# Second stage of a two-stage transformer kernel: transposes, feed-forward product, shifted sum and input split placed elsewhere in their steps

### Which function is being tuned?

```python
def shift_tokens(t):
    a, s = jnp.split(t, 2, -1)
    s = jnp.pad(s, ((0, 0), (1, 0), (0, 0)))[:, :-1]
    return jnp.concatenate([a, s], -1)
...
for i in range(DEPTH):                                   # 6
    x = attn_layer(shift_tokens(x), Wqkv[i], q_scale[i], k_scale[i], Wo[i]) + x
    x = ffn_layer(shift_tokens(x), ln_g[i], ln_b[i], W1[i], b1[i], W2[i], b2[i]) + x
# attn_layer: q, k, v of 16 heads x 64; q, k = l2norm * scale, rotary with a position scale;
#             softmax over a window of 32 tokens back (blocks of 32); out @ Wo
# ffn_layer:  layernorm; a, gate = split(xn @ W1 + b1); (a * gelu(gate)) @ W2 + b2     (341 wide)
```

### What does the change do?

On TensorE the transposes of P go ahead of the scores, except in steps 5 to 7 of odd sequences (`behind`), where they stay after them; in step 5 the second feed-forward product goes ahead of P times V. On VectorE the shifted sum xs2 goes to the start of step 5, and in odd sequences to the end of step 4, between the copy of OO and the reciprocal of the exponentials' sums. On ScalarE the split of the next sequence's input moves from step 6 to the end of step 1, and the logarithm and exponential of the feed-forward norm in step 7 go behind the copy of the transposes and the squares. On GpSimd the low part of that split moves from step 6 to step 2.

```diff
--- before.py
+++ after.py
@@ -543,6 +543,18 @@
 
             attention0(pe, prepare, body, finish)
 
+            def turned(G, p, k0, k1):
+
+                if present(p, 4, k0, k1):
+                    pe.wait_ge(sc_ready, G - 3 + FIRST)
+                    pe.wait_ge(pt_ready, G - 4 + FIRST)
+                    for i in range(HPC):
+                        for t in range(TQ):
+                            k, at_key = TQ * i + t, KB * t
+                            last = nc.tensor.transpose(TT[:, k * P:(k + 1) * P],
+                                                       pp[:, p % 2, i, at_key:at_key + P], ident)
+                    last.then_inc(t_done, 1)
+
             def step(l, n, at, p, k0, k1, k2, k3, role, odd):
                 G = n * NCH + p
                 if k0:
@@ -560,6 +572,9 @@
                         last = mm(o, wh[:, c:c + P], xh[:, odd, :], start=False, stop=True)
                     last.then_inc(qk_done, 1)
 
+                behind = odd and k2 and p >= 5
+                if not behind:
+                    turned(G, p, k0, k1)
                 if present(p, 2, k0, k1):
                     par = p % 2
                     pe.wait_ge(max_ready, G - 2 + FIRST)
@@ -575,16 +590,8 @@
                                   start=True, stop=True)
                     last.then_inc(s_done, 1)
 
-                if present(p, 4, k0, k1):
-                    pe.wait_ge(sc_ready, G - 3 + FIRST)
-                    pe.wait_ge(pt_ready, G - 4 + FIRST)
-                    for i in range(HPC):
-                        for t in range(TQ):
-                            k, at_key = TQ * i + t, KB * t
-                            last = nc.tensor.transpose(TT[:, k * P:(k + 1) * P],
-                                                       pp[:, p % 2, i, at_key:at_key + P], ident)
-                    last.then_inc(t_done, 1)
-
+                if behind:
+                    turned(G, p, k0, k1)
                 if k1 and p == 5:
                     pe.wait_ge(xs2_ready, n + FIRST)
                     if k2:
@@ -628,25 +635,6 @@
                                   start=(c == 0), stop=(c == NCH - 1))
                     if p == 4:
                         last.then_inc(y_done, 1)
-                if present(p, 4, k0, k1):
-                    par, c = p % 2, (p - 4) % NCH
-                    pe.wait_ge(pt_ready, G - 3 + FIRST)
-                    pe.wait_ge(ptp_ready, G - 3 + FIRST)
-                    pe.wait_ge(aot_ready, G - 4 + FIRST)
-                    if p == 4:
-                        pe.wait_ge(v_ready, 4 * n + 2 + FIRST)
-                    if p == 0:
-                        pe.wait_ge(v_ready, 4 * n + FIRST)
-
-
-                    for i in range(HPC):
-                        mm(OO[i * HD:(i + 1) * HD, 0:KB], vs[:, 0, c, i, :], pt[:, par, i, 0, :],
-                           start=True, stop=False, skip_group_check=True)
-                    for i in range(HPC):
-                        last = mm(OO[i * HD:(i + 1) * HD, P:T], vs[:, 1, c, i, :], pt[:, par, i, 1, 0:P],
-                                  start=False, stop=True, skip_group_check=True)
-                    last.then_inc(pv_done, 1)
-
                 if k3 and p == 5:
                     if role is None or role == "last":
                         pe.wait_ge(w2_in, l * 16 + 16)
@@ -659,6 +647,25 @@
                         last = mm(FF[:, T:2 * T], wf[:, F_2 + j * P:F_2 + (j + 1) * P], fval[:, 1 - odd, j, :],
                                   start=(j == 0), stop=(j == FC - 1))
                     last.then_inc(w2_done, 1)
+                if present(p, 4, k0, k1):
+                    par, c = p % 2, (p - 4) % NCH
+                    pe.wait_ge(pt_ready, G - 3 + FIRST)
+                    pe.wait_ge(ptp_ready, G - 3 + FIRST)
+                    pe.wait_ge(aot_ready, G - 4 + FIRST)
+                    if p == 4:
+                        pe.wait_ge(v_ready, 4 * n + 2 + FIRST)
+                    if p == 0:
+                        pe.wait_ge(v_ready, 4 * n + FIRST)
+
+
+                    for i in range(HPC):
+                        mm(OO[i * HD:(i + 1) * HD, 0:KB], vs[:, 0, c, i, :], pt[:, par, i, 0, :],
+                           start=True, stop=False, skip_group_check=True)
+                    for i in range(HPC):
+                        last = mm(OO[i * HD:(i + 1) * HD, P:T], vs[:, 1, c, i, :], pt[:, par, i, 1, 0:P],
+                                  start=False, stop=True, skip_group_check=True)
+                    last.then_inc(pv_done, 1)
+
                 if k2 and p == 0:
                     up(n - 2, 0)
                 if role == "second" and p == 6:
@@ -818,6 +825,8 @@
                                                wa[:, W_SC + 2 * i:W_SC + 2 * i + 1], None, ALU.mult)
                     last.then_inc(tables_ready, 1)
                     dve.wait_ge(tables_ready, l + 1 + FIRST)
+                if k1 and p == 5 and not (odd and k2):
+                    shifted(n, at)
                 if present(p, 4, k0, k1):
 
                     dve.wait_ge(sc_ready, G - 3 + FIRST)
@@ -826,12 +835,6 @@
                     v.transpose(pt[P - WIN:P, p % 2, :, 0, P:KB], pp[0:WIN, p % 2, :, P:KB]).then_inc(ptp_ready, 1)
                 if k2 and 1 <= p <= 3:
                     value(n - 2, p - 1, odd, k3)
-                if k1 and p == 5:
-                    dve.wait_ge(y_done, n + FIRST)
-                    x = slot(stream, at[1])
-                    v.tensor_tensor(xs2[0:HD, :], YY[0:HD, 0:T], x[0:HD, :], ALU.add)
-                    v.tensor_tensor(xs2[HD:P, 1:T], YY[HD:P, 0:T - 1], x[HD:P, 0:T - 1], ALU.add)\
-                        .then_inc(xs2_ready, 1)
                 if k3 and p == 6:
                     if role is None or role == "last":
                         dve.wait_ge(w2_in, l * 16 + 16)
@@ -888,8 +891,18 @@
                     if c == 0 and k1:
                         dve.wait_ge(y_done, n - 1 + FIRST)
                     v.tensor_copy(aot[:, odd if p >= 4 else 1 - odd, c, :], OO[:, 0:T]).then_inc(aot_ready, 1)
+                if late and k1:
+                    shifted(n, at)
                 if late:
                     sums(G, p, k0, k1)
+
+            def shifted(n, at):
+
+                dve.wait_ge(y_done, n + FIRST)
+                x = slot(stream, at[1])
+                v.tensor_tensor(xs2[0:HD, :], YY[0:HD, 0:T], x[0:HD, :], ALU.add)
+                v.tensor_tensor(xs2[HD:P, 1:T], YY[HD:P, 0:T - 1], x[HD:P, 0:T - 1], ALU.add)\
+                    .then_inc(xs2_ready, 1)
 
             def sums(G, p, k0, k1):
 
@@ -1046,20 +1059,9 @@
                     act.wait_ge(n_done, G + FIRST)
                     act.wait_ge(rn_ready, G - 1 + FIRST)
                     a(lg[:, :], NV[:, 0:T + 4], ACT.Ln).then_inc(log2_ready, 1)
-                if k1 and p == 7:
-                    act.wait_ge(fvar_done, n + FIRST)
-                    a(logv[:, :], FF[:, T:2 * T], ACT.Ln, bias=eps[:, 0:1]).then_inc(flog_ready, 1)
                 if present(p, 1, k0, k1):
                     act.wait_ge(log2_ready, G + FIRST)
                     a(NV[:, 0:T + 4], lg[:, :], ACT.Exp, scale=-0.5).then_inc(rn_ready, 1)
-                if k1 and p == 7:
-                    act.wait_ge(flog_ready, n + FIRST)
-                    a(rstd[:, :], logv[:, :], ACT.Exp, scale=-0.5).then_inc(frstd_ready, 1)
-                if p == 6 and k0 and at[4] is not None:
-                    if k1:
-                        act.wait_ge(qk_done, n * NCH + FIRST)
-                        act.wait_ge(v_done, 4 * n + FIRST)
-                    shift(n + 1, 1 - odd, slot(stream, at[4]))
                 turn = odd and k2 and p == 3
                 if turn:
                     nc.scalar.preload_act_table_set("gelu_and_others")
@@ -1073,6 +1075,11 @@
                     act.wait_ge(qkx_ready, G + 1 + FIRST)
                     act.wait_ge(n_done, G + FIRST)
                     a(sq[:, :], QK[:, :], ACT.Square).then_inc(sq_ready, 1)
+                if k1 and p == 7:
+                    act.wait_ge(fvar_done, n + FIRST)
+                    a(logv[:, :], FF[:, T:2 * T], ACT.Ln, bias=eps[:, 0:1]).then_inc(flog_ready, 1)
+                    act.wait_ge(flog_ready, n + FIRST)
+                    a(rstd[:, :], logv[:, :], ACT.Exp, scale=-0.5).then_inc(frstd_ready, 1)
                 if k2 and p in (1, 2):
                     gate(n - 2, p, odd, k3)
                 if turn:
@@ -1083,6 +1090,11 @@
                     if odd and k2 and p == 4:
                         exponentials(G - 1, 3, k0, k1)
                     exponentials(G, p, k0, k1)
+                if p == 1 and k0 and at[4] is not None:
+                    if k1:
+                        act.wait_ge(qk_done, n * NCH + FIRST)
+                        act.wait_ge(v_done, 4 * n + FIRST)
+                    shift(n + 1, 1 - odd, slot(stream, at[4]))
                 if k1 and p == 5:
                     act.wait_ge(cen_done, n + FIRST)
```

(14 more changed lines are left out.)

### What did one profiled run look like?

One profiled execution on the slowest core, in us unless ns is written; L12 is line 12 of the kernel. 1 busy time (PEld: TensorE's weight loads), 2 busy tenths in 40 slices (PEclk: granted clock), 3 DMA queues, 4 the chain that ended last, 5 costly groups with the idle time before them and its releaser, 6 DMA issues.

```text
span 4729.5 us, 120507 instructions
## 1 busy us (share of the span) xinstructions
PE 4506.5 (95%) x33712; PEld 3517.7 (74%) x33712; DVE 3590.9 (76%) x14136; ACT 3450.1 (73%) x11475; POOL 3706.0 (78%) x5602
## 2 busy tenths in 40 slices
PE   8999799999999999999999999999999999999997
PEld 5666577777777777777777777777777777777775
DVE  5666478778778787778787777787777877788876
ACT  4555477777777777777777777778777777777775
POOL 4444488888878888878888888888888888888885
PEclk9999799999999999999999999999999999999999
DMA  1000000000000000000000000000000000000000
GB/s 72 0 0 0 2 13 2 2 2 2 9 17 2 2 2 2 10 17 2 2 2 2 9 17 2 2 2 2 9 17 2 2 2 2 11 2 2 2 2 19
DMA packets 8896, 31.39 MB, mean 7 GB/s; under 512 B 704, under 2 KB 5568, under 8 KB 7232
## 3 DMA queue, kind: packets, MB, share of 16 engines
q1 hardware_dynamic: 8256, 23.92, 1.4%
HBM read 21.82 MB, written 2.10 MB: 5 GB/s over the span
## 4 chain that ended last, share of the span: by engine, by line
PE 50%; POOL 24%; issue 14%; DVE 7%; ACT 4%; DVEq 1%; POOLq 0%; DMA 0%; ACTq 0%; SPq 0%
POOL pp L1185 8%; POOL qkr L1212 7%; PE TN L584 5%; PE TN L678 4%; PE QY L627 4%; DVE qkx L852 4%; PE OO L643 4%; POOL qks L1201 3%; PE SS L571 3%; PE QY L558 3%; PE FF L659 3%; PE TN L680 3%; PE OO L522 2%; PE TN L505 2%; PE QY L559 2%
## 5 line engine op out<-in xcount | busy, mean ns | idle before, releaser
L1125 ACT ACTIVATE pp<-pp,nb 128x128 f32<-128x128 f32 (+1 forms) x3072 | 1235.6, 404 | 454.2 <-DVE nb L929 454.2
L1201 POOL TENSOR_TENSOR qks<-qkx,sinw 128x512 f32<-128x512 f32 x768 | 980.7, 1277 | 646.0 <-DVE qkx L852 632.5
L1212 POOL TENSOR_TENSOR qkr<-qkc,qks 128x512 f32<-128x512 f32 x768 | 982.5, 1279 | 3.9
L929 DVE CUSTOM_DVE_ANT_0 pp<-SS,cst,rq 128x128 f32<-128x128 f32 (+1 forms) x3072 | 938.7, 361 | 19.3 <-PE TN L584 10.2
L1185 POOL TENSOR_SCALAR pp<-pp,rec 128x160 f32<-128x160 f32 (+1 forms) x2304 | 861.6, 392 | 0.0
L1070 ACT ACTIVATE pt<-TN 128x512 f32<-128x512 f32 x768 | 457.4, 596 | 361.3 <-PE TN L584 356.6
L851 DVE TENSOR_TENSOR qkc<-QY,cosw 128x512 f32<-128x512 f32 x768 | 528.6, 688 | 165.6 <-PE QY L560 148.5
L826 DVE STREAM_TRANSPOSE pt<-pp 32x64 f32<-32x64 f32 x768 | 182.8, 238 | 571.3 <-POOL pp L1185 567.6
L1125 ACT ACTIVATION_READ_ACCUMULATOR pp<-pp,nb 128x1 f32 x3072 | 577.6, 188 | 0.0
L852 DVE STREAM_SHUFFLE qkx<-QY 128x512 f32<-128x512 f32 x768 | 563.8, 734 | 0.0
L1075 ACT ACTIVATE sq<-QY 128x512 f32<-128x512 f32 x768 | 456.0, 594 | 137.7 <-DVE qkx L852 137.4
(11 more groups left out here) (154 smaller groups left out, 10751.8 us busy)
## 6 DMA issues: line engine op xcount, KB each, us to landing
wa<-in_attn_w SPq DMA_DIRECT2D x6, 1538.0 KB, 7.2
wf<-in_ffn_w SPq DMA_DIRECT2D x6, 512.0 KB, 3.7
wf<-in_ffn_w SPq DMA_DIRECT2D x6, 388.0 KB, 4.4
stream<-in_x SPq DMA_DIRECT2D x4, 512.0 KB, 12.3
out_y<-skip SPq DMA_DIRECT2D x4, 512.0 KB, 3.6
toep<-in_toeplitz SPq DMA_DIRECT2D x1, 1536.0 KB, 10.8
cst<-in_consts SPq DMA_DIRECT2D x1, 1296.5 KB, 7.5
wf<-in_ffn_w SPq DMA_DIRECT2D x6, 192.5 KB, 2.5
```

What stands on the lines that cost most here:

```text
L929: last = v.tensor_tensor_reduce(pp[:, par, i, lo:hi], SS[:, i, lo:hi], cst[:, C_LOCAL + lo:C_LOCAL + hi], rq[:, par, k:k + 1], BIG, ALU.ad ...
L1125: last = a(pp[:, par, i, lo:hi], pp[:, par, i, lo:hi], ACT.Exp, bias=nb[:, par, k:k + 1], scale=-1.0, accum_out=psum[:, par, k:k + 1])
L1201: g.tensor_tensor(qks[:, p % 2, :], qkx[:, p % 2, :], sinw[:, :], ALU.mult).then_inc(qks_ready, 1)
L1212: g.tensor_tensor(qkr[:, par, :], qkc[:, par, :], qks[:, par, :], ALU.add).then_inc(qkr_ready, 1)
```

### What were the times without the change?

| | |
|---|---|
| time, median of 3 runs | 4743.21 us (4741.79 to 4745.37) |
| time of the profiled execution | 4731.31 us |
| its span | 4729.5 us |
| busy TensorE matmul / weight load | 95% / 74% |
| busy GpSimd / VectorE / ScalarE | 78% / 76% / 73% |
| granted TensorE clock, mean | 0.984 of full speed |
| chain that ended last: TensorE / GpSimd / issue / VectorE / ScalarE | 50% / 24% / 14% / 7% / 4% |

### Did it help?

The kernel now needs 0.81% less time.

The changed kernel took 4705.78 us (median of 4 runs, 4700.23 to 4706.02) beside 4742.5 us for the kernel before (the three runs of the table above and a fourth); the ratio is 0.9919, with a 95% interval of 0.9903 to 0.9935. So it is faster by 0.8%, some 38 us.

A forecast was written before the change was run, and what follows sets the result against it. The prediction took TensorE to bound the second stage; 63 us of waits gone in steps 6 and 7 less 10 us lost in step 5 gave 53 us, so 4690 us, with a range of 4655 to 4735 us.

The forecast's parts named there:

- TensorE bounds the second stage: Whole second stage: TensorE is busy nearly throughout, so only its remaining idle time can be won, most of it before P times V.
- The waits of steps 6 and 7 go: P times V in steps 6 and 7: waits of 0.68, 0.38 and 0.25 us vanish, 1.31 us a pair, 63 us in all.
- The moved split helps in step 6 through ScalarE's copy: Step 6: the input split leaves ScalarE and GpSimd just ahead of the copy and normalisation; counted within the 63 us.
- the sum: Forecast total: 63 us gained in steps 6 and 7 less 10 us lost in step 5, 53 us.
- In step 5 the second product waits for GpSimd's product: Step 5: the second product, now first, makes TensorE wait for GpSimd's product, so step 5 gives nothing.
- the late reciprocal delays the normalisation by 0.8 us: Odd sequences: shifted sum ahead of the reciprocal makes normalisation and GpSimd's product slip some 0.8 us; step 5 lengthens up to 0.7 us.
- Most of that is taken back in step 6: Odd step 6: most of step 5's lengthening is recovered there, leaving a cost of perhaps 0.2 us a pair, 10 us in all.
- Early transposes cost nothing elsewhere: Steps outside 5 to 7: the prediction counted no cost for transposes ahead of the scores.

### Why was the prediction right in sign and range, and where it missed?

The measured time of 4705.78 us lies within the range of 4655 to 4735 us, and the change is faster, as forecast; the gain is about 38 us where 53 us were forecast. That the number came so near is in part luck: one gain was left out, one loss was put at a fifth of its size, and most of the gain that was counted came by another way than the one named.

**The main cause of the measured gain is the input split that left step 6, and on GpSimd, not on ScalarE.** Alone it took the kernel before to a ratio of 0.9930, which can't be told from the whole change's 0.9919; with it put back alone the changed kernel was slower than before, at 1.0087. The split's 1.37 us on GpSimd stood ahead of the normalisation of P in step 7, and the transposes of step 0 waited for that, as did VectorE, 1.14 us, with all that followed on it. Moved alone, it cut TensorE's wait before the transposes from 32.7 to 6.8 us, and steps 0 and 1 from 5.49 and 5.50 to 5.25 and 5.28 us. The halves on ScalarE and GpSimd were always moved together; that it is GpSimd's is read from the waits, not from a run with one half alone. In the middle of a layer the moved split alone gave 0.92 us a pair of sequences, more than the 0.48 us of the whole change; at the layers' edges it gave 4.3 us against 13.5, and outside the 96 sequences its run took 6.3 us longer than the kernel before, at a mean granted clock of 0.981 of full speed beside 0.984. What that cost was not isolated.

**The rest of the change gave and took about the same, and what it gave did not come from the early transposes.** With the whole change but P times V ahead of the second product and the reciprocal ahead of the shifted sum, as in the kernel before, the ratio was 0.9793, 1.4% below the moved split alone. Putting the second product ahead of P times V and the shifted sum ahead of the reciprocal took 1.3% of it away again. Those 1.4% lie in odd steps 5 to 7, which took 5.76, 4.47 and 4.48 us instead of 6.23, 4.84 and 5.06 with the moved split alone; there the transposes stay behind the scores. In even sequences, where they go ahead, the kernel was 0.12 us slower. What it has besides is the shifted sum gone from its old place in VectorE's step 5, and the logarithm and exponential behind the copy in step 7. The traces bear this out: TensorE no longer waits 0.52 us for the shifted sum in odd step 5, VectorE is 0.6 us less late in odd step 6, ScalarE is 0.81 us idle before the copy there where it had come straight from the split, and in step 7 the logarithm and exponential (0.46 and 0.41 us) no longer run just ahead of the copy. But no run has either of the two parts alone, so their shares, and whether they need the early transposes of the other steps, are not shown.

Point by point:

- *TensorE bounds the second stage, and only its idle time can be won.* Right in the main. Its busy time was 4506.5 us before and 4510.0 us after; the idle time of the four groups that wait fell by 33.6 us and the span by 31.1 us.
- *The waits of steps 6 and 7 go, 1.31 us a pair of sequences, because the scores between transposes and P times V give the copy time.* The size was nearly right, 1.02 us, and the reason was not. 0.96 us of it lie in odd sequences, where `behind` keeps the transposes after the scores in these steps. Early transposes alone left odd steps 6 and 7 at 5.05 and 4.85 us, the moved split alone left their sum at 9.90; they came to 4.47 and 4.47 to 4.54 us only in the kernels with the shifted sum and the logarithm and exponential moved as well. In even sequences, where the reason applies, step 6 gained 0.28 us, and step 7 lost 0.22 us of it.
- *The moved split helps in step 6 through ScalarE's copy.* This step held in the wait and failed in the time. With the split moved alone the wait in odd step 6 fell from 0.68 to about 0.1 us, but TensorE then waited 0.30 us for the squares and 0.59 instead of 0.38 us for the copy of step 7. With the split put back alone in the changed kernel, step 6 stayed at 4.47 and 4.19 us. The split acts in steps 0 and 1, which the sum didn't contain: in the whole change they gained 0.81 us a pair, forecast as 0.
- *In step 5 the second product waits for GpSimd's product, and the late reciprocal delays the normalisation by 0.8 us.* Right. The reciprocal came 5.76 us after the start of odd step 4 instead of 5.01 (2072.35 - 2066.59 and 2088.32 - 2083.31), 0.75 us later; GpSimd waited 0.96 us for the reciprocal, the transposes 0.60 us, the second product 0.73 us (odd) and 0.27 us (even).
- *Most of that is taken back in step 6, so that it costs 0.2 us a pair.* This step failed, and it is the one that cost most. Step 5 grew by 0.86 us (odd) and 0.21 us (even), 1.07 us a pair. With the reciprocal ahead of the shifted sum again, odd step 5 fell by 0.89 us while steps 6 and 7 stayed at 4.47 us, and the kernel gained 0.7%. The mistake was to use the same 0.68 us of step 6 twice, once as a gain and once as the room that takes up the slip.
- *Early transposes cost nothing elsewhere.* This was left out of the sum. They need the normalisation 0.7 us earlier: with the split still in step 6, step 0 grew to 6.24 us and the early transposes alone made the kernel 1.0% slower. And steps 2 to 4 take 5.32 or 5.33 us in all six kernels with early transposes, 5.27 or 5.28 us in both without; that is 0.3 us a pair.

So a pair of sequences in the middle of a layer gained 0.48 us instead of 1.1 (before minus after, 42.93 - 42.57 and 41.57 - 41.45): 1.02 in steps 6 and 7 and 0.81 in steps 0 and 1, less 1.07 in step 5 and 0.3 in steps 2 to 4. That makes some 19 us over the 72 sequences by their sums; the 24 at the layers' edges, which the sum had counted like all others, gave 13.5 us.

### What carries over to other kernels?

When an order of work is changed on the bounding engine, list for each block what it waits for and when that lands, on the other engines' timelines: a block moved to the front blocks all that stands behind it. A wait may be spent only once, as a gain or as room for a slip. And a block on an engine with slack on average can still be the one that sets a wait a step or two later; test each part of a bundle alone and each part undone. Here one part alone brought as much as the whole, two others cost 1.3%, and what the two that were never run alone brought can only be read from the waits. A wait that goes can also come back a little later on the same engine: look at the length of the steps, not at one wait.

### What was not expected of the hardware?

The order alone of transposes (128 rows) and scores (64 rows) on TensorE is worth 0.05 us a step without any wait in the profile: steps 2 to 4 took 5.32 or 5.33 us with the transposes first and 5.27 or 5.28 us with the scores first, over all kernels that were run. What makes it was not isolated.

TensorE's busy time in the profile is not fixed by its instructions: with 33712 matmuls each it was 4510.0 us in the changed kernel and 4486.6 us (97% of the span) in the one with both parts of step 5 undone, which is 73 us shorter by span. Part of it can be waiting: in step 1 of the kernel before the first feed-forward product started 0.21 us later than with the split moved, and the profile shows TensorE busy, since the ends of matmuls are modelled. The Trainium skill, "Perfetto Trace Analysis", section "Identifying the Most-Contended Engine", says that the busy share of matmuls is a poor measure of how near a kernel is to its limit, because they are pipelined. These traces agree: at 95% busy the kernel before still had 2.1% to give to a new order of the same work.
